# Six sums moved to GpSimd, one filter and one normalisation moved to later items, and the order of the last sums, in an eight-core convolution, attention and gating kernel

**Profile.** How to read it: one execution, slowest core, us unless ns; L and a number is a source line. 1 busy time by engine, 2 the same in 40 slices (tenths; PEclk the granted TensorE clock), 3 DMA queues, 4 the chain that set the end, 5 groups by cost and what they waited for, 6 DMA issues and landing times.

```text
span 1058.2 us, 16622 instructions; the slowest of 8 cores (1055.0 to 1058.2 us)
## 1 busy us (share of the span) xinstructions
PE 1010.7 (96%) x5314; PEld 475.7 (45%) x5314; DVE 715.6 (68%) x1057; ACT 427.3 (40%) x686; POOL 261.9 (25%) x327
## 2 busy tenths in 40 slices
PE   1778999999999999999999999999999999999997
PEld 1654544444444444444444444444444444433333
DVE  5897768767776256677776348787878754465555
ACT  3757634333332343333333255565556412044332
POOL 0774300001212111121221100011210100467765
PEclk9899999999999999999999999999999999999999
DMA  9944348789998798999989667768787889999884
GB/s 277 331 167 115 104 144 248 233 243 291 311 311 269 228 272 288 305 299 293 313 284 295 197 215 221 246 220 267 228 262 247 274 249 262 275 294 307 252 258 153
DMA packets 62857, 265.77 MB, mean 251 GB/s; under 512 B 7666, under 2 KB 7938, under 8 KB 60722
## 3 DMA queue, kind: packets, MB, share of 16 engines
q1 hardware_dynamic: 48340, 216.16, 63.6%
q0 software_dynamic: 14288, 48.44, 16.0%
q10 hardware_dynamic: 144, 0.12, 0.0%
HBM read 234.44 MB, written 30.43 MB: 250 GB/s over the span
## 4 chain that ended last, share of the span: by engine, by line
PE 87%; DVE 6%; issue 2%; DMA 2%; ACT 2%; DVEq 0%; SPq 0%; ACTq 0%
PE PS L220 85%; DVE AL L227 3%; DVE AL L269 2%; PE PS L224 2%; DMA AL<-x 1%; ACT AL L231 1%; DMA AL<-cw 1%; ACT PS L233 1%; DVEq L59 0%; DVE AL L1086 0%; SPq L73 0%; DVE tNm L786 0%; DVE tNmh L288 0%; DVE AL L978 0%; DVE tMv L276 0%
## 5 line engine op out<-in xcount | busy, mean ns | idle before, releaser
L220 PE MATMUL PS<-AL 128*128 128x512 bf16 (+4 forms) x4750 | 946.2, 367 | 4.3 <-ACT AL L231 3.3
L220 PEld LDWEIGHTS PS<-AL 128*128 128x128 bf16 (+3 forms) x4750 | 427.5, 102 | 511.2 <-issue 42.2
L227 DVE TENSOR_TENSOR AL<-AL 128x512 bf16<-128x512 f32 (+1 forms) x582 | 402.7, 720 | 145.8 <-PE PS L220 92.4
L231 ACT ACTIVATE AL<-AL 128x1024 bf16<-128x1024 f32 (+1 forms) x205 | 215.8, 1055 | 334.8 <-PE PS L220 294.3
L227 POOL TENSOR_TENSOR AL<-AL 128x512 bf16<-128x512 f32 (+1 forms) x83 | 126.6, 1536 | 75.8 <-ACT AL L231 43.7
L227 DVE TENSOR_TENSOR AL<-PS,AL 128x512 bf16<-128x512 f32 (+2 forms) x129 | 104.9, 814 | 38.8 <-PE PS L220 22.5
L231 ACT ACTIVATE AL<-PS 128x512 f32<-128x512 f32 (+2 forms) x88 | 55.9, 669 | 53.5 <-PE PS L220 27.6
L1086 DVE SCALAR_TENSOR_TENSOR AL<-AL,tSc,PS 128x1024 f32<-128x1024 f32 x32 | 41.0, 1280 | 52.1 <-PE PS L220 50.7
L231 ACT ACTIVATE AL<-AL,tScb 128x1024 f32<-128x1024 f32 (+1 forms) x33 | 37.0, 1124 | 82.1 <-DVE AL L1086 82.1
L224 PE MATMUL PS<-tCst,AL 128*128 128x128 f32 (+2 forms) x272 | 41.6, 298 | 25.7 <-DVE AL L227 9.8
L231 ACT ACTIVATE AL<-PS,tCst 128x512 bf16<-128x512 f32 (+1 forms) x56 | 36.5, 680 | 61.7 <-PE PS L220 61.6
(11 more groups left out here) (67 smaller groups left out, 255.1 us busy)
## 6 DMA issues: line engine op xcount, KB each, us to landing
AL<-cw SPq DMA_DIRECT2D x192, 768.0 KB, 6.6
AL<-x SPq DMA_DIRECT2D x16, 1024.0 KB, 29.9
AL<-x POOLq DMA_DIRECT2D x32, 512.0 KB, 7.3
out<-AL SPq DMA_DIRECT2D x31, 512.0 KB, 5.0
AL<-pw POOLq DMA_DIRECT2D x16, 512.0 KB, 8.4
AL<-pw SPq DMA_DIRECT2D x16, 512.0 KB, 7.6
wbs<-AL POOLq DMA_DIRECT2D x28, 256.0 KB, 7.7
AL<-wbs SPq DMA_DIRECT2D x24, 256.0 KB, 10.5
```

Of the source, the lines that this page charges most:

```text
L220: return PE.do(lambda e: e.matmul(out, lhsT, rhs, start=start, stop=stop, skip_group_check=skip), *toks, tok=tok)
L227: return eng.do(lambda e: e.tensor_tensor(out, a, b, op), *toks, tok=tok)
L231: return AC.do(lambda e: e.activation(out, in_, func, bias=bias, scale=scale), *toks, tok=tok)
```

**Old kernel.**

| what | value |
|---|---|
| median of 3 runs | 1060.77 us (1059.42 to 1061.2) |
| profiled execution, its own time | 1059.76 us |
| its span on the slowest core | 1058.2 us (cores: 1055.0 to 1058.2) |
| busy share: TensorE, VectorE, ScalarE, GpSimd | 96%, 68%, 40%, 25% |
| chain of waits that ended last: TensorE, VectorE, DMA, ScalarE | 87%, 6%, 2%, 2% |

**Reference program.**

```python
xn = layernorm(x)                                  # over the last axis, 4096 wide
y = conv1d(xn, conv_w, width=3, padding='SAME') + conv_b   # 4096 -> 3 * 1024
q, k, v = split(y, 3)                              # then per-head projections wq, wk, wv
p = softmax(causal(q @ k.T / 8))                   # blocks of 128 rows, 16 heads of 64
s = ((p @ v) @ wo + bo) @ proj_w + proj_b
logits = xn @ router_weight.T + router_bias        # 64 experts
w_dense = top8(softmax(logits)); w_sum = sum(w_dense)
g = silu(xn * w_sum + w_dense @ expert_bias)
out = x + s * g
```

**Modification.** It does four things. The sum v1 of the odd items of the first quarter (1, 3, 5, 7) goes from VectorE to GpSimd, and that of two more items of the second quarter (9 and 13); items 8, 10, 12 and 14 had theirs there already, so ten sums of the first half are on GpSimd. The preparation of filter tile 1 goes from item 16 to the end of item 17. The first quarter's normalisation of tile 3 goes from item 14 to item 15, ahead of that of tile 7. In the very last piece the two products come first and then the two sums with x, where before each half had its product and then its sum.

```diff
         applies = {0: [(4, 1)], 1: [(4, 2)], 2: [(4, 3)], 3: [(1, 0)], 4: [(1, 1)], 5: [(1, 2)],
                    6: [(5, 0)], 7: [(5, 1)], 8: [(1, 3)], 9: [(5, 2)], 10: [(5, 3)], 11: [(2, 0)],
-                   12: [(6, 0)], 14: [(3, 0)], 15: [(7, 0)]}
+                   12: [(6, 0)], 15: [(3, 0), (7, 0)]}
...
                 if st_ == 16:
                     prep(0)
-                    prep(1)
...
                 k_v0 = tt(GP, vout(0), cq(O0), cq(O1), ALU.subtract, k_ec, k_oc, k_p)
-                if pt == 1 and i % 2 == 0:
+                if pt == 0 and i % 2 or pt == 1 and i % 4 != 3:
                     k_v0 = tt(GP, vout(1), E0, O1, ALU.add)
                 else:
                     tt(DV, vout(1), cq(E0), cq(cw(bO)), ALU.add, k_ec, k_oc, tok=False)
...
                 for j, what in applies.get(st_, ()):
                     apply(j, [what])
+                if st_ == 17:
+                    prep(1)
...
             else:
+                ks = [tt(DV, gw[i][:, h, :], bank(4 * ((m + 1) % 2) + h), gw[i][:, h, :], ALU.mult,
+                         g_half[h], s_half[h]) for h in range(2)]
                 for h in range(2):
-                    k = tt(DV, gw[i][:, h, :], bank(4 * ((m + 1) % 2) + h), gw[i][:, h, :], ALU.mult,
-                           g_half[h], s_half[h])
-                    k = tt(DV, gw[i][:, h, :], gw[i][:, h, :], xg[i][:, h, :], ALU.add, k)
+                    k = tt(DV, gw[i][:, h, :], gw[i][:, h, :], xg[i][:, h, :], ALU.add, ks[h])
                     w_last.append(SY.dma(S(f"sLAST{h}"), dst[:, h, :], gw[i][:, h, :], k))
```

**Outcome.** The edit hardly moved the run time (-0.47%).

| | before | after |
|---|---|---|
| median of 4 runs each, us | 1060.45 | 1055.01 (1054.66 to 1056.98) |
| ratio of the times | | 0.9953, 95% interval 0.9936 to 0.9970 |
| profiled execution, its own time | 1059.76 | 1056.98 |
| median span of the eight cores | 1057.65 | 1052.4 |

The account below looks back on a forecast made before the run. VectorE was taken to pace the first half up to the boundary, TensorE from then on. The terms 1.3 + 1.0 + 1.8 + 0.1 made 4.2 us, cut to 3.8: 1057.0 us, between 1053.6 and 1060.4.

Parts of the forecast that it names:

- the two places: The two stretches where the change should act, TensorE not setting the pace; the first from about 25 to 85 us.
- 1.3 us for the four sums of the first quarter and 1.0 us for the two of the second: Items 0 to 15: gains from moving six sums off VectorE, part of up to 3.9 us lost to waits and GpSimd's lag.
- The second filter's three sums taken out of the boundary and paid back behind a later item: At the boundary: 2.5 us taken out, partly returning behind the next item where VectorE has some slack; counted 1.8 us.
- The tail: Last piece: new order removes a wait between dependent operations but puts two stores closer together; gain 0.1 us.
- The normalisation: First quarter's tile 3, moved to item 15: fills idle time of ScalarE and counts nothing.
- GpSimd as the engine that sets the pace: First half: GpSimd holds ScalarE's buffers while the second filter delays items behind the boundary; 1062 us, chance 0.07 for slower.
- Something may be lost again in the later stretches: Later stretches paced by filter loads: part of the summed 4.2 us may be lost, so 3.8 us was forecast.

**Why the prediction was right, and which terms were off.**

The prediction was 1057.0 us, within 1053.6 to 1060.4, and faster; measured was 1055.01. The direction, the range and the two places were right, and the size was 5.4 us where 3.8 were forecast. In what follows the boundary is VectorE's first filter sum in item 16, and the first block is the convolution's first output block, which ends at about 200 us; stretches are medians of the eight cores.

The main cause is VectorE's first half. In items 0 to 15 it is the engine that sets the pace: it was busy for 8.7 of the 10 us from 30 us on and for 9.8 of the 10 us from 50 us on, and a sum on it costs 0.60 us from start to start. Six of them moved to GpSimd shortened the stretch up to the boundary from 56.46 to 53.14 us, 3.3 of the 3.6 us that six steps make. With the sums moved alone it took 53.24 us. The items with numbers 7, 9 and 13 gave all of 1.8 us (35.09 to 33.30 us over that part), items 1, 3 and 5 gave 1.5 of 1.8.

Point by point:

- "1.3 us for the four sums of the first quarter and 1.0 us for the two of the second": this term was undersized, 2.3 for a measured 3.3 us. I took ScalarE's 4.7 us of waits ahead of VectorE's sums for time in which the sums are free. But VectorE's waits for ScalarE in this stretch didn't shrink: they were 3.5 us before and 3.7 us after by the medians of the cores, the longest of them 2.41 us both times, at 49.25 us before and at 47.56 us after. The waits moved earlier together with the work, and the steps came out nearly in full.
- The second filter's three sums taken out of the boundary and paid back behind a later item, "1.8 us": 1.95 us were measured from the boundary to the end of the first block, with the whole change. The sum of moving out 2.5 us and getting part back is right there, but it isn't a property of the move. With the filter moved alone TensorE's first router product of item 16 came 1.9 us sooner behind the boundary, only 0.7 us of that was left at the block's end, and the time was 1059.8 against 1060.3 us. I treated the parts as independent, and they aren't, so that this term came out so close is partly luck.
- The tail, "0.1 us": 0.3 us on VectorE's side (5.14 to 4.85 us).
- The normalisation, "counts nothing": right in the sum. Without it and without the new order of the last sums the kernel took 1055.6 us, and from the boundary to the first block's end it took 124.13 us in place of 124.00. Two small effects lie behind that: with the normalisation moved the first router product of item 16 came later (4.44 us behind the boundary in place of 4.24), and a collision of VectorE's next filter sums with GpSimd, told below, stayed on three cores in place of eight.
- GpSimd as the engine that sets the pace, which was named as the way to a loss: the mechanism is real, only not at ten sums. With all 16 sums moved and the rest of the change the kernel took 1059.6 us, and TensorE waited 5.9 to 7.3 us at the boundary for a chain that led to GpSimd. With ten sums, GpSimd's idle time of 17.6 us fell to 8.4 and was not used up.
- "Something may be lost again in the later stretches": 0.4 us more were spent after the first block, in spite of the shorter tail. The six kernels with parts or variants of the change have the same code in the middle and differ from each other by as much there (850.1 to 850.8 us), so this isn't told from scatter.

The sums and the filter gave more together (4.8 us) than alone (2.1 and 0.5 us). Each of these times is uncertain by about 1 us, so the stages say it better: from the boundary to the first block's end the sums alone cost 0.6 us and the filter alone gave 0.7, and together they gave 1.8, a surplus of 1.7 us. As far as the traces show it, it comes from two things:

- With the sums alone, GpSimd runs closer behind, and a second one of its short copies falls into VectorE's six filter sums. These took 5.6 to 5.8 us on seven cores, where six cores had 5.1 before with one copy in them, and from the boundary to the first router product of item 16 it took 7.05 us in place of 6.43. The two cores of the kernel before that had no copy in them took 4.3 us for the sums, and 124.5 and 124.6 us from the boundary to the block's end where the others took 126.0. With three filter sums left, the same overlap (2.7 us in place of 2.08) costs little: with the whole change TensorE waited at most 0.33 us for VectorE behind it.
- With the filter alone, GpSimd waited 1.6 to 2.9 us at item 20 for its own next instructions. Six more instructions ahead of that point, real sums or idle copies, move the fetch to an earlier place and the wait disappears. Idle copies alone got back 0.7 us of the stretch up to the first block's end.

Added up, 0.6 and 0.7 us explain 1.3 of the 1.7 us. That the first 0.6 us are the overlap is read from the lengths of the operations and from the cores with and without it; no run took the overlap away alone. The remaining 0.4 us lie mostly right behind the boundary: up to the first router product of item 16 it took 4.24 us with the sums and the filter moved, and 4.59 us with the filter and the idle copies. The cause of that stays open.

The filter alone loses another 1.0 us to an overlap of the same kind: with the second filter's sums ahead of them the third filter's take 2.92 us in place of 2.08, and TensorE waits 0.72 us for VectorE, on all eight cores. The idle copies didn't change that, and with sums and filter together it is there as well, so it is no part of the surplus.

**What to carry to other kernels.**

Where one engine paces a chain of items, an operation moved off it can be worth nearly its start-to-start step there (3.3 of 3.6 us here), even if the profile shows that engine waiting here and there; what ended this was the receiving engine's own cost for an item (3.5 us for three operations and two copies here, against an item of about 3.5 us). Check the handover at the end of such a stretch separately: work in a burst on the pacing engine is what the helper's lag collides with. And don't take a part of a change for useless because it gives nothing alone: the filter move gave 0.5 us alone and 2.6 us on top of the sums (1058.25 to 1055.61).

**What the runs showed of the hardware.**

VectorE and GpSimd slow each other when VectorE reads two operands from SBUF. With the filter moved alone, three such sums took 2.08 us on all eight cores with GpSimd idle. With the whole change the same three took 2.66 to 2.71 us with the end of a GpSimd sum and a short copy in them, and that copy took 0.65 us in place of 0.19. A whole GpSimd sum and a copy in three of them made 2.92 us. A copy that began together with the three took 0.73 us and left them at 2.08 us (cores 1, 4 and 5 of the kernel before, at about 90 us). Sums with one operand in PSUM kept their 0.68 us with GpSimd 94% busy beside them (the kernel before, 50 to 60 us). The Trainium skill, "GPSIMD Engine Reference", section "Key points", says that the engine shares its SBUF interfaces with VectorE and that they contend when a VectorE instruction has two SBUF inputs; this case's traces agree, with the numbers above.

GpSimd's instructions arrive by DMA, and a straight program can wait for them. The packet of queue 14 came at 96 to 100 us with the filter moved alone, right behind a filter load (on core 3 the load kept the DMA engines 91% busy from 96 to 98 us and the packet followed), and GpSimd idled 1.6 to 2.9 us; with six more GpSimd instructions and nothing else changed it came at 90 to 96 us and the idle time was gone. The Trainium skill, "CRC Debugging", section "Comparing the Two Runs", names queue 14 as that of the sequencer's instruction refill; the runs agree. So a change in the number of instructions on an engine can move a time by some tenths of a microsecond (0.7 us in the stretch above) without any of its work being the reason.
